# Another order of the first batch's work: three banks for the single-head maxima, scores later, experts chosen from the logits, weight pieces moved

**Profile.** One profiled execution on the slowest core, in us unless ns is written; L12 is line 12 of the kernel. 1 busy time (PEld: TensorE's weight loads), 2 busy tenths in 40 slices (PEclk: granted clock), 3 DMA queues, 4 the chain that ended last, 5 costly groups with the idle time before them and its releaser, 6 DMA issues.

```text
span 2058.3 us, 27120 instructions
## 1 busy us (share of the span) xinstructions
PE 1935.0 (94%) x10944; PEld 843.0 (41%) x10944; DVE 961.6 (47%) x1494; ACT 732.4 (36%) x892; POOL 495.3 (24%) x582
## 2 busy tenths in 40 slices
PE   6678389899999999999999999999999999999998
PEld 4213245333334545533334555533333544444443
DVE  6676644465433554375532654366543353121122
ACT  4168322224453523224454523213454432211211
POOL 7676687200021520000011431000012241000013
PEclk9899599999999999999999999999999999999999
DMA  6762585611222564112122355212121344112323
GB/s 233 255 240 104 205 294 200 221 63 62 75 100 93 177 223 148 67 70 74 63 100 95 123 186 211 63 74 87 69 93 73 123 154 174 63 61 82 143 80 125
DMA packets 93336, 264.88 MB, mean 129 GB/s; under 512 B 11280, under 2 KB 47376, under 8 KB 84496
## 3 DMA queue, kind: packets, MB, share of 16 engines
q1 hardware_dynamic: 93200, 263.06, 35.7%
HBM read 181.10 MB, written 81.92 MB: 128 GB/s over the span
## 4 chain that ended last, share of the span: by engine, by line
PE 78%; DVE 7%; POOL 4%; DMA 4%; ACT 2%; issue 2%; SPq 2%; POOLq 0%; DVEq 0%; ACTq 0%
PE ps L996 29%; PE ps L1007 28%; PE ps L887 6%; PE ps L798 4%; PE ps L873 3%; PE ps L839 3%; POOL xres L704 1%; DVE mpart L1301 1%; PE ps L927 1%; PE ps L814 1%; DMA wst<-in_w 1%; PE ps L942 1%; PE ps L777 1%; DVE mpart L1297 1%; DMA scr_qk<-qks 1%
## 5 line engine op out<-in xcount | busy, mean ns | idle before, releaser
L1007 PE MATMUL ps<-wring,hid 128*128 128x512 f16 x3072 | 701.9, 381 | 6.8 <-DMA wring<-scr_w 6.8
L996 PE MATMUL ps<-ht,wring 128*128 128x512 f16 x3072 | 698.8, 382 | 6.4 <-DMA wring<-scr_w 6.4
L996 PEld LDWEIGHTS ps<-ht,wring 128*128 128x128 f16 x3072 | 294.4, 98 | 384.9 <-issue 60.8
L1007 PEld LDWEIGHTS ps<-wring,hid 128*128 128x128 f16 x3072 | 287.6, 98 | 391.9 <-issue 79.0
L1104 ACT ACTIVATE p<-ps 128x1024 f32<-128x1024 f32 x256 | 259.1, 1026 | 332.5 <-PE ps L873 331.9
L1297 DVE TENSOR_REDUCE mpart<-ps 128x2 f32<-128x1024 f32 x214 | 261.4, 1225 | 202.9 <-PE ps L839 202.1
L1442 DVE TENSOR_TENSOR hid<-act,hid 128x512 f16<-128x512 f32 x128 | 100.0, 781 | 348.7 <-ACT hid L1156 348.3
L1155 ACT ACTIVATE act<-ps,b 128x512 f32<-128x512 f32 x128 | 87.9, 686 | 352.4 <-PE ps L996 352.4
L691 POOL TENSOR_TENSOR vare_y<-mv_y,eps 128x1 f32<-128x1 f32 x32 | 6.1, 192 | 710.8 <-DVE mv_y L1251 710.8
L1461 DVE SCALAR_TENSOR_TENSOR zt<-ps,tvs,zt 128x512 f32<-128x512 f32 x128 | 95.3, 745 | 172.3 <-PE ps L1007 172.3
L887 PE MATMUL ps<-p,v 128*32 128x512 f32 x1024 | 137.0, 608 | 1.2 <-ACT p L1104 1.0
(11 more groups left out here) (140 smaller groups left out, 1581.1 us busy)
## 6 DMA issues: line engine op xcount, KB each, us to landing
wring<-scr_w SPq DMA_DIRECT2D x64, 1024.0 KB, 5.7
scr_w<-wso SPq DMA_DIRECT2D x36, 512.0 KB, 6.5
xa<-in_x SPq DMA_DIRECT2D x32, 512.0 KB, 4.4
xres<-in_x SPq DMA_DIRECT2D x32, 512.0 KB, 4.1
scr_x<-xres SPq DMA_DIRECT2D x32, 512.0 KB, 2.6
scr_z<-zt SPq DMA_DIRECT2D x32, 512.0 KB, 2.9
zt<-scr_z SPq DMA_DIRECT2D x32, 512.0 KB, 4.0
x1b<-scr_x SPq DMA_DIRECT2D x32, 512.0 KB, 3.8
```

The costliest lines, as they stand in the source:

```text
L996: last = pe.matmul(dst, wring[:, slot, c, w, f % 2 * P:(f % 2 + 1) * P], ht[a][:, c, half * BANK:(half + 1) * BANK], start=third == 0 and ...
L1007: last = pe.matmul(dst, hid[a][:, c, t * P:(t + 1) * P], wring[:, 2 * dh:2 * dh + 2, c, w, :], start=c == 0 and i == 0, stop=c == DC - 1 a ...
```

**Old kernel.**

| | before |
|---|---|
| time, median of 3 | 2061.8 us |
| profiled execution: time, span | 2060.01 us, 2058.3 us |
| TensorE busy | 1935.0 us (94%) |
| VectorE busy | 961.6 us (47%) |
| ScalarE busy | 732.4 us (36%) |
| GpSimd busy | 495.3 us (24%) |
| TensorE in the span's 40 slices, in tenths | 6678389899999999999999999999999999999998 |
| granted TensorE clock in the 40 slices, in tenths | 9899599999999999999999999999999999999999 |
| one two-bank maximum (214 of them), one single-bank maximum (84) | 1225 ns, 683 ns |
| one exponential of 128x1024 | 1026 ns |

**Task.**

```python
def attn(x):                               # x: 4 x 1024 x 1024, float32; 8 heads of 16
    qk = (x @ Wqk.T + bqk).reshape(b, n, 8, 16, 2);  v = x @ Wv.T + bv
    p = softmax(q @ k.T) / sqrt(128)       # per head, 1024 x 1024
    return (p @ v) @ Wo.T + bo
def moe(h):
    text, vision = mean(abs(h[:, 307:])), mean(abs(h[:, :307]))      # per batch
    g = softmax(concat(h, text / (vision + 1e-8)) @ gate_w + gate_b) # 3 experts
    val, idx = top_k(g, 2);  val = val / (sum(val) + 1e-8)
    for i in range(2):
        j = idx[:, 0, i]                   # the first token chooses for its batch
        out += val[..., i] * (act_j(h @ w1[j] + b1[j]) @ w2[j] + b2[j])
    return out
x = x + layernorm(attn(layernorm(x)))
x = x + layernorm(moe(layernorm(x)))
```

**Change tried.**

`FIRST`, the slot at which the experts start, goes from 237 to 244, and the slots of the first batch behind slot 77 are drawn up anew. 26 steps of the maxima use two banks at once where 22 did; the others rotate over banks 0, 1 and 7, except close to a transpose that needs bank 7. The second pass starts at slot 39 where it started at slot 35, so 26 of its pairs lie behind the maxima where 22 did. Of the weight pieces, 28 lie ahead of `FIRST` (seven between slots 77 and 148, none in slots 149 to 244) where 27 did (three in slots 217 to 225); a piece is loaded two slots of the list ahead where it was one. The sums of absolute values go to TensorE tile by tile and are added behind the matmul; the experts are chosen from the logits of the first token, by ten small instructions, ahead of the softmax, where it was done by twenty behind it. The first load of expert weights is in two halves, the high parts first. In the second layer of the first job two quarters of the weights are loaded at slots 29 and 39 of the job and wait for their own pieces alone, where they waited for all at slots 45 and 46.

```diff
-FIRST = 237
+FIRST = 244
...
-WIDE = 22
+WIDE = 26
...
-    first = 35
-    pairs = (77, 79, 83, 84, 87, 89, 94, 97, 101, 102, 106, 107, 110, 114, 115, 120, 121, 126, 127, 134, 138, 139)
-    exps = (78, 81, 84, 87, 89, 91, 96, 99, 102, 104, 107, 109, 111, 116, 118, 122, 125, 129, 134, 137, 139, 141)
-    steps = (85, 90, 94, 103, 108, 122, 124, 129, 132, 140, 144)
...
+    first = 39
+    pairs = (77, 78, 80, 82, 86, 90, 91, 94, 95, 98, 102, 103, 109, 110, 114, 116, 119, 123, 124, 128, 131, 133, 138, 142, 144, 146)
+    exps = (78, 80, 83, 86, 88, 91, 93, 95, 98, 100, 103, 108, 111, 113, 116, 118, 120, 126, 128, 130, 135, 137, 141, 144, 146, 148)
+    steps = (83, 92, 96, 99, 107, 111, 117, 121, 129, 134, 139, 147, 152)
...
-        scores=table((*range(first, first + 42), *pairs)), exps=table((*range(first, first + 42), *exps)),
+        scores=table((*range(first, 77), *pairs)), exps=table((*range(first, 77), *exps)),
...
-        gate=table((154, 167, 173, 180, 195, 206, 222, 228)), sums=231, order=235, onward=235)
...
+        gate=table((171, 177, 192, 212, 218, 225, 233, 237)), sums=239, order=242, onward=241)
...
-        gate=moved(hidden, glags[2]), sums=sums, order=sums + 7, onward=onward)
+        gate=moved(hidden, glags[2]), sums=sums, order=sums + 4, onward=onward)
...
-SPLIT_SLOT = {(9, 10, 12)[n] if n < 3 else 13 + 16 * (n - 3) // 5 if n < 23 else 111 if n == 23
-              else 217 + 4 * (n - 24) if n < 27 else FIRST + 1 + 15 * (n - 27) // 8: n for n in range(NSPLIT)}
+SPLIT_SLOT = {(9, 10, 12)[n] if n < 3 else 13 + 64 * (n - 3) // 18 if n < 21 else (77, 85, 94, 105, 121, 132, 148)[n - 21] if n < 28
+              else FIRST + 1 + 15 * (n - 28) // 8: n for n in range(NSPLIT)}
+SPLIT_SLOT_OF = {n: K for K, n in SPLIT_SLOT.items()}
+SAVE_SLOT = {SPLIT_SLOT_OF[n + 3] if n + 3 < 28 else 148 + 6 * (n - 24) if n < 28 else SPLIT_SLOT_OF[n + 3] if n + 3 < NSPLIT
+             else SPLIT_SLOT_OF[NSPLIT - 1] + 2 * (n - NSPLIT + 4) - 1: n for n in range(NSPLIT)}
 RING = 4
+def single_banks():
+    of, turns, n, last = [], {}, 0, {0: ("max", 2 * WIDE), 1: ("max", 2 * WIDE), TURN_BANK: ("max", 0)}
+    for k in sorted({*BARE.maxima, *BARE.mturn, *BARE.back}):
+        if k in BARE.mturn:
+            turns["turn", BARE.mturn[k]] = last[TURN_BANK][1] if last[TURN_BANK][0] == "max" else 0
+            last[TURN_BANK] = ("turn", BARE.mturn[k])
+        if BARE.maxima.get(k, 0) >= WIDE:
+            near = any(j in BARE.mturn or j in BARE.back for j in range(k - 1, k + 3))
+            for _ in range(2):
+                bank = n % 2 if near else SINGLE_BANKS[n % 3]
+                of.append((bank, *last[bank]))
+                n += 1
+                last[bank] = ("max", 2 * WIDE + n)
+        if k in BARE.back:
+            turns["back", BARE.back[k]] = last[TURN_BANK][1] if last[TURN_BANK][0] == "max" else 0
+            last[TURN_BANK] = ("back", BARE.back[k])
+    return of, turns
+SINGLE_BANKS, TURN_BANK = (0, 1, 7), 7
+SINGLE, TURNED = single_banks()
...
-                    sp.wait_ge(split_saved[i], splits_in_place(i, NSPLIT if layer else 6 * q + 6) * 16)
-            sp.dma_start(wring[:, slot].rearrange("p c a n -> p (c a n)"),
-                         scr["w"][layer][bass.ds(e, 1), q].rearrange("o p n -> (o p) n")).then_inc(unit_in[slot], 16)
+                    sp.wait_ge(split_saved[i], splits_in_place(i, (NSPLIT if q >= 2 else NSPLIT // 2 + 6 * q + 6) if layer else 6 * q + 6) * 16)
+            src = scr["w"][layer][bass.ds(e, 1), q].rearrange("o p n -> (o p) n")
+            if job == 0 and layer == 0 and q == 0:
+                halves = src.rearrange("p (c a n) -> p c a n", c=DC, a=2)
+                for a in range(2):
+                    sp.dma_start(wring[:, slot, :, a, :], halves[:, :, a, :]).then_inc((first_high, unit_in[slot])[a], 16)
+            else:
+                sp.dma_start(wring[:, slot].rearrange("p c a n -> p (c a n)"), src).then_inc(unit_in[slot], 16)
...
-            n = SPLIT_SLOT.get(K, 0)
-            if n >= 3:
-                save_split(n - 3)
-                if n + 1 < NSPLIT:
-                    load_split(n + 1)
-            if K in (max(SPLIT_SLOT) + 1, max(SPLIT_SLOT) + 2, max(SPLIT_SLOT) + 4):
-                save_split(NSPLIT - 3 + (K - max(SPLIT_SLOT)) // 2)
+            if K in SAVE_SLOT:
+                save_split(SAVE_SLOT[K])
+            if RING - 2 <= SPLIT_SLOT.get(K, 0) < NSPLIT - 2:
+                load_split(SPLIT_SLOT[K] + 2)
...
-                if sk == (44 if job == 0 else 16):
+                if sk == (46 if job == 0 else 16):
...
-                if sk == (45 if job == 0 else 25):
+                if sk == (29 if job == 0 else 25):
...
-                if sk == (46 if job == 0 else 37):
+                if sk == (39 if job == 0 else 37):
...
+                bank = max_bank(b, i) + j
                 if b == 0 and i >= WIDE:
-                    pe.wait_ge(max_free, 2 * i - 2 if i == WIDE else 2 * i - 1 + j)
+                    bank, kind, n = SINGLE[2 * (i - WIDE) + j]
+                    if kind == "max":
+                        pe.wait_ge(max_free, n)
+                    elif kind == "turn":
+                        pe.wait_ge(mlo_done, n + 1)
+                    else:
+                        pe.wait_ge(o_norm, n + 1)
                 rows = slice(j * HR, j * HR + QKROWS)
-                last = pe.matmul(ps[:, max_bank(b, i) + j, :], qa[rows, hp, qt * P:(qt + 1) * P],
+                last = pe.matmul(ps[:, bank, :], qa[rows, hp, qt * P:(qt + 1) * P],
...
+            pe.wait_ge(abs_done, (b + 1) * TT)
             pe.wait_ge(oolo_done, (b + 1) * TT)
-            pe.matmul(ps[:, O_BANK, 0:2], ones[:], parts[:], start=True, stop=True).then_inc(sums_mm, 1)
+            pe.matmul(ps[:, O_BANK, 0:TT + 1], ones[:], asum[:, 0:TT + 1], start=True, stop=True).then_inc(sums_mm, 1)
...
-                    if q == 0:
+                    if q == 0 and job == 0:
+                        pe.wait_ge(first_high, 16)
+                    elif q == 0:
...
+                if job == 0 and n == 0 and w:
+                    pe.wait_ge(unit_in[4], 16)
...
-            dve.wait_ge(abs_done, (b + 1) * TT)
-            nc.vector.reduce_sum(gs[:, 0:1], asum[:, 0:SPLIT_TILE], AX.X)
-            link(nc.vector.reduce_sum(gs[:, 1:2], asum[:, SPLIT_TILE:TT], AX.X))
-            link(nc.vector.tensor_tensor(gs[:, 2:3], asum[:, SPLIT_TILE:SPLIT_TILE + 1], vision_rows[:], ALU.mult))
-            nc.vector.tensor_tensor(parts[:, 0:1], gs[:, 0:1], gs[:, 2:3], ALU.add)
-            nc.vector.tensor_tensor(parts[:, 1:2], gs[:, 1:2], gs[:, 2:3], ALU.subtract).then_inc(sums_ready, 1)
+            dve.wait_ge(abs_done, b * TT + SPLIT_TILE + 1)
+            if b:
+                dve.wait_ge(sums_mm, b)
+            link(nc.vector.tensor_tensor(asum[:, SPLIT_TILE:SPLIT_TILE + 1], asum[:, TT + 1:TT + 2], vision_rows[:],
+                                         ALU.mult))
+            nc.vector.tensor_tensor(asum[:, SPLIT_TILE + 1:SPLIT_TILE + 2], asum[:, TT + 1:TT + 2],
+                                    asum[:, SPLIT_TILE:SPLIT_TILE + 1], ALU.subtract).then_inc(sums_ready, 1)
         def gate_b_part(b):
             dve.wait_ge(sums_mm, b + 1)
-            link(nc.vector.tensor_scalar(gs[:, 3:4], ps[:, O_BANK, 0:1], 1.0 / (VISION * D), 1e-8, ALU.mult, ALU.add))
+            nc.vector.reduce_sum(gs[:, 0:1], ps[:, O_BANK, 0:SPLIT_TILE + 1], AX.X)
+            link(nc.vector.reduce_sum(gs[:, 1:2], ps[:, O_BANK, SPLIT_TILE + 1:TT + 1], AX.X))
+            link(nc.vector.tensor_scalar(gs[:, 3:4], gs[:, 0:1], 1.0 / (VISION * D), 1e-8, ALU.mult, ALU.add))
             link(nc.vector.reciprocal(gs[:, 4:5], gs[:, 3:4]))
-            link(nc.vector.scalar_tensor_tensor(out=gs[:, 5:6], in0=ps[:, O_BANK, 1:2],
-                                                scalar=1.0 / ((NT - VISION) * D), in1=gs[:, 4:5], op0=ALU.mult,
-                                                op1=ALU.mult))
+            link(nc.vector.scalar_tensor_tensor(out=gs[:, 5:6], in0=gs[:, 1:2], scalar=1.0 / ((NT - VISION) * D),
+                                                in1=gs[:, 4:5], op0=ALU.mult, op1=ALU.mult))
             link(nc.vector.scalar_tensor_tensor(out=gbase[:], in0=gw_ratio[:], scalar=gs[:, 5:6], in1=gate_b[:],
                                                 op0=ALU.mult, op1=ALU.add))
             dve.wait_ge(gate_mm, (b + 1) * TT)
             link(nc.vector.scalar_tensor_tensor(
                 out=lg[:], in0=ps[:, GATE_BANK, 0:TT * NE].rearrange("p (t e) -> p t e", e=NE), scalar=1.0 / WS,
                 in1=gbase[:].unsqueeze(1).to_broadcast([P, TT, NE]), op0=ALU.mult, op1=ALU.add))
+            a, c, d = (lg[0:1, 0, k:k + 1] for k in range(NE))
+            def flag(k, x, y, op):
+                return nc.vector.tensor_tensor(jt[:, k:k + 1], x, y, op)
+            flag(0, c, d, ALU.is_ge)
+            flag(1, c, a, ALU.is_gt)
+            flag(2, d, a, ALU.is_gt)
```

(80 more changed lines are left out.)

**Estimate beforehand.** TensorE was taken to bound the kernel from the first expert on, chains of waits in the first batch before that (first 250 us). 11 - 4 + 8 + 9 + 3 = 27 us less gave 2035 us, between 2014 and 2050.

**After the run.** The edit saved 1.6% of the run time.

The changed kernel takes 2029.3 us (median of four, 2026.3 to 2041.4) against 2063.6 us before: ratio 0.984, 95% interval 0.981 to 0.987, 34 us less. The profiled executions have spans of 2058.3 us and 2027.0 us, 31.3 us apart.

| stage | before, us | after, us | difference |
|---|---|---|---|
| start to first score matmul | 88.0 | 89.7 | +1.7 |
| both passes, to the last maximum's matmul | 70.9 | 60.6 | -10.3 |
| to the last low part of the second norm | 71.7 | 85.2 | +13.5 |
| gate, to the first expert matmul | 20.7 | 9.7 | -11.1 |
| first layer of the first job | 146.1 | 129.6 | -16.6 |

A forecast was written before the change was run, and what follows sets the result against it.

The forecast's parts named there:

- the second layer's wait of 6.8 us for its weights: Ahead of the first job's second layer: TensorE's wait for weights shrinks by 3 us, as pieces end earlier.
- The third bank and the later scores: Slots shared by both passes: 42 cost 69.5 us; 38 at 1.4 and four two-bank maxima make 58.4, 11 us less.
- The first scores' wait for the maxima: First score matmul, waiting 9.2 us for maxima through HBM: wider piece spacing and four slots of delay hide 8 us.
- The stretch ahead of the gate: Behind the shared slots, first batch: four exponentials move there and add about 4 us on ScalarE.
- the danger: Slots 77 to 148: seven pieces hold up GpSimd and VectorE, 69 us grow by half, about 2068 us; slower: 0.05.
- The gate: First batch's gate: waits of 10.1 us for the choice of experts and 6.4 us for their weights shrink, 9 us together.

**Why the prediction was right, and its parts were not.**

The forecast was 2035 us, 27 us less, from the first batch's stage of 250 us. The measured 2029.3 us (34 us less) lie in its range, but the main cause acts in a place to which the forecast gave 3 us.

**The main cause is the expert weights' pieces, which are split earlier, with their loads issued further ahead.** With the pieces alone put back to their old places, stores and loads, the kernel took 2042.9 us, 13.6 of the 34 us, and the first layer of the first job went from 129.6 us back to 143.0 us. In the old order GpSimd split three pieces during the gate, then waited 27 us for the next ones to land, and the statistics of batch 1's rows, which GpSimd finishes, stood between them; TensorE waited for those rows (9.9 us with the pieces put back, 2.6 us in the changed kernel), and its matmuls took 133.1 us against 126.9 us, at a granted clock of 0.94 against 0.99. With only the loads put back to one piece ahead, that layer took 136.8 us, and the wait for batch 1's rows was 8.5 us: half of the effect. The other half is the pieces' places and stores together.

**The forecast took 3 us off the second layer's wait of 6.8 us for its weights, as the pieces end earlier.** The step that failed is to size the pieces by that one wait. The whole wait went, which is 6.8 of the 16.6 us that the first layer lost; 5.1 us more came from the wait for batch 1's rows and 4.7 us from matmuls at a higher clock. Both come back with the pieces put back, and the sum left both out. The second layer took 1.4 us less. The early loads of the second layer, which look like the remedy, are not needed: with them put back alone the kernel took 2030.1 us. They would have ended the wait of 6.8 us too, for with the pieces put back and these loads kept it stayed away; what came back there were the rows and the clock.

**The third bank and the later scores were sized at 11 us: 1.4 us in place of 1.65 us for each of the 38 slots that both passes share, and four slots made two-bank steps of 1.3 us.** The step that failed is to count 1.4 us for all 38 slots. Two slots did take 2.70 us where the banks rotate, but by the slot list 16 of the 38 lie near a transpose, keep two banks and take 3.3 us for two; all 38 took 60.6 us, 1.6 us each. With two banks everywhere the kernel took 2034.1 us, and its last maximum ended 5.3 us later: the third bank is worth about 5 us. Four shared slots fewer, at 1.65 us, make 6.6 us; together that is a little more than the 10.3 us by which the stretch of both passes got shorter. That the clock came back to its full level later (a mean of 0.90 there against 0.94) would explain the rest; no run isolates it.

**The first scores' wait for the maxima was to shrink by 8 of 9.2 us.** It shrank to 5.6 us, but four more two-bank maxima of 1.2 us ran in that time, and the first score matmul came 1.7 us later than before. In the chain the maxima still stood behind the same weight pieces in SyncE's queue; the pieces of the first 80 us ended within 1 us of their old times.

**The stretch ahead of the gate was to grow by 4 us, for four exponentials more, and grew by 13.5 us.** The forecast named the danger, seven pieces beside residuals and norms, but gave it no place in the sum. In the chain of after, this stretch runs on GpSimd from 160.7 to 192.9 us, through five pieces with statistics and residuals between them. With the pieces put back the stretch took 79.7 us in place of 85.2 us, so they cost 5.5 us there; four exponentials of 1.03 us are another 4 us by the forecast's own count; some 4 us stay open, and no run isolates them. This ate what the maxima had gained: the first expert matmul came 6.2 us earlier, where 24 us were forecast.

**The gate was sized at 9 us, for a shorter choice of experts, a silent GpSimd and the first weights in two halves; it gave 11.1 us.** The mechanism was right: TensorE's wait for the choice went from 10.1 to 2.5 us, the one for the weights from 6.4 to 5.3 us. With the old choice from the softmax's scores, the time from the last low part to the choice was 6.5 us against 3.8 us, so the shorter choice is worth 2.7 us; with pieces back in the gate it was 7.6 us, so GpSimd's silence is worth 3.8 us or more. Before, it was 13.7 us. No run isolates the 3.4 us left over: GpSimd was busy for 12.1 us of the old gate and for 6.6 us with the pieces put back, and the sums come earlier too. In the timeline of before one sees how GpSimd's work reaches VectorE (start us, us, engine, line, operation):

```profile
231.50 0.16 DVE L1360 TENSOR_TENSOR parts<-gs 128x1 f32<-128x1 f32 x1
231.54 2.12 POOL L721 TENSOR_TENSOR wso<-wst,wso 128x1024 f16<-128x1024 f32 x1
231.58 2.10 DVE L1361 TENSOR_TENSOR parts<-gs 128x1 f32<-128x1 f32 x1
```

An addition and a subtraction of one column: the first took 0.16 us, the second, begun 0.08 us later, 2.10 us, and it ended with the GpSimd instruction that had begun in between. The Trainium skill, page "SBUF — State Buffer", section "SBUF: two separate sides", has VectorE's operations with two SBUF inputs and GpSimd's that read SBUF share a port pair as an exclusive lock, held for the whole instruction; the rows agree.

**One gain was not seen at all.** In the changed kernel the gate matmuls of batches 1 to 3 come one slot later. With that alone undone the kernel took 2038.0 us, 8.7 us more: a wait of 2.3 us per batch, and a dip of the clock behind it. Between the profiles of before and after, these stretches differ by 7.1 us. The forecast read only the first 450 us of the trace for waits and dismissed the rest as bound by TensorE.

So the sum was right by compensation: by stages, 1.7 us lost and 10.3 us won up to the last maximum (19 us were forecast), 13.5 us lost behind it (4), 11.1 us won in the gate (9), 16.6 us in the first layer and 1.4 us behind it (3), 7.1 us in the later batches (none): 31.3 us between the profiles.

**What to carry to other kernels.**

A background job on a side engine is judged by what stands between its pieces in the queues, not by the one wait at its end: here GpSimd's waiting of 27 us for late loads showed on TensorE as two waits in different places (7.7 and 6.8 us) and a lower clock. Issue such loads one step further ahead, and keep the job out of short serial chains on a neighbouring engine. And read the waits of the steady state too, even where the bounding engine is 99% busy: a wait of 2 us that repeats was worth a quarter of this change.

**What the hardware showed that was not expected.**

The clock's return after the stall at 75 to 90 us varies between executions of the same instructions. From 90 to 120 us the mean granted clock was 0.80 in the changed kernel's profile and 0.50 in the one of the kernel with the old choice of experts, whose edit lies 120 us later; TensorE did 141 and 109 matmuls there, and the last maximum ended at 150.3 and 156.3 us. In two other executions with the same instructions there (the early loads put back, the gate matmuls one slot earlier) it came back as in the changed kernel: 0.76 from 90 to 115 us in all three, 0.50 in the odd one. Such a difference of 6 us stands beside a spread of 15 us among the changed kernel's own runs (2026.3 to 2041.4 us); what triggers it was not found. The Trainium skill, page "TensorE: Matmul & The Clock Gate", Part 1, section "What's actually happening", says that the number of half-rate matmuls at a kernel's start differs between runs of one kernel; the two counts of matmuls agree, for a stall inside the kernel.

The clock also fell behind a short wait: one of 2.3 us in the gate was followed by a mean granted clock of 0.98 over the batch's stretch in one batch of three before, and in three of three with the gate matmuls one slot earlier, where the slower matmuls cost 1.7 us per batch beside 1.7 us more idle time.
